# Score stage of a graph layer: where the source scores are added and when edge numbers are widened

### Which function is being tuned?

```python
h = (x @ W.T).reshape(n, H, D)                    # H = 8 heads, D = 32
h_src, h_dst = h[src], h[dst]
alpha = einsum('ehd,hd->eh', h_src, a_src) + einsum('ehd,hd->eh', h_dst, a_dst)
enc = relu(edge_attr @ edge_W.T + edge_b).reshape(-1, H, D)
alpha = alpha + sum(enc * h_dst, axis=-1)
...
attn = softmax of leaky_relu(alpha) over the edges of one dst
out = segment_sum(h_src * attn[..., None], dst)
```

### What does the change do?

The source scores no longer go through the product buffer: `pr` has one extra column per head (target) instead of two, and VectorE adds the source scores of a whole block to the block's sums, one unit after the block's last reduction; the block's sums go into `al` one unit after that. The addition of the extra tiles moves one unit later. The dst numbers of a block and of its extra tiles lie beside each other in one table and come by one transfer with a semaphore of its own; the other three loads of a block have another, for which TensorE waits. Widening is spread: the extra part and the first quarter in units 7 and 9 of the block before, the others in units 1, 3 and 5 of the block itself. The gather semaphores are allocated once for the whole kernel.

```diff
+            act.dma_start(t["d_loc"][:, 0:G * W].rearrange("w (k n) -> w k n", n=W), loc8[:, :, :]).then_inc(laid, 16)
+            act.dma_start(t["d_loc"][:, G * W:(G + 1) * W], xloc8[:, :]).then_inc(laid, 16)
...
-        pr = f.sb("pr", [P, 2, 2, H, D + 2])
+        pr = f.sb("pr", [P, 2, 2, H, D + 1])
...
-        LOADED = 5 * 16
+        LOADED = 3 * 16
...
-                sp.dma_start(dl8[:, b, 0:BW], t["d_loc"][None, bass.ds(i * BW, BW)].broadcast_to([P, BW])).then_inc(dl_in[b], 16)
-                sp.dma_start(dl8[:, b, BW:BW + W], t["d_xloc"][None, bass.ds(i * W, W)].broadcast_to([P, W])).then_inc(dl_in[b], 16)
+                sp.dma_start(dl8[:, b, :], t["d_loc"][bass.ds(i, 1), :].broadcast_to([P, BW + W])).then_inc(dl_in[b], 16)
...
-                o, d, k = (redx, D + 1, n) if n < XU else (red, D + 2, n - XU)
+                o, k = (redx, n) if n < XU else (red, n - XU)
...
+            def add_source(i, u, turn):
+                dve.wait_ge(as_s, turn * (U * GP // GG) + ((u + 1) * GP - 1) // GG + 1)
+                dve.wait_ge(red_s, i * UN + UN)
+                o = red[:, u % 2, :]
+                nc.vector.tensor_tensor(o, o, asr[:, bass.ds(i * (GP * H), GP * H)], ALU.add).then_inc(src_s, 1)
+
             def add_block(i, u):
-                dve.wait_ge(red_s, i * UN + UN)
+                dve.wait_ge(src_s, i + 1)
...
                         if since(i, 1):
                             reduce(UN - 1, m - 1, 1 - v, u - 1)
-                            add_block(i - 1, u - 1)
                     else:
                         if n == XU + 1 and since(i, 1):
                             dve.wait_ge(add_s, i * 2 + 1)
                         reduce(n - 1, m - 1, 1 - v, u)
-                        if n == XU:
+                        if n == 1 and since(i, 1):
+                            add_source(i - 1, (u - 1) % U, turn - (1 if u == 0 else 0))
+                        if n == 2 and since(i, 1):
+                            add_block(i - 1, u - 1)
+                        if n == XU + 1:
                             add_extra(i, u)
...
-                    act.wait_ge(dl_in[b], LOADED * (turn * (U // 2)) + LOADED * (u // 2 + 1))
+                    act.wait_ge(dl_in[b], 16 * (turn * (U // 2)) + 16 * (u // 2 + 1))
...
-                        act.wait_ge(as_s, turn * (U * GP // GG) + ((u + 1) * GP - 1) // GG + 1)
                     relu(m, v)
-                    if n >= XU:
-                        origin(n, m, v, i)
                     if n or since(i, 1):
                         target(m - 1, 1 - v)
-                    if n >= UN - BS - 1 and (not isinstance(i, int) or i + 1 < NBL):
-                        widen(i + 1, (u + 1) % U, turn + (u + 1) // U, n - (UN - BS - 1) - 1)
+                    if n >= UN - 3 and n % 2 and (not isinstance(i, int) or i + 1 < NBL):
+                        widen(i + 1, (u + 1) % U, turn + (u + 1) // U, n // 2 - UN // 2 + 1)
+                    if n < 2 * BS - 2 and n % 2:
+                        widen(i, u, turn, n // 2 + 1)
...
-                pe.wait_ge(dl_in[b], LOADED * (turn * (U // 2)) + LOADED * (u // 2 + 1))
+                pe.wait_ge(ea_in[b], LOADED * (turn * (U // 2)) + LOADED * (u // 2 + 1))
```

More of the change, by code:

```diff
@@ L273, in _ @@
             act.wait_ge(loc_s, 2)
-            act.dma_start(t["d_loc"].rearrange("(w k n) -> w k n", w=NW, n=W), loc8[:, :, :]).then_inc(laid, 16)
+            act.dma_start(t["d_loc"][:, 0:G * W].rearrange("w (k n) -> w k n", n=W), loc8[:, :, :]).then_inc(laid, 16)
             act.wait_ge(xloc_s, 1)
-            act.dma_start(t["d_xloc"].rearrange("(w n) -> w n", n=W), xloc8[:, :]).then_inc(laid, 16)
+            act.dma_start(t["d_loc"][:, G * W:(G + 1) * W], xloc8[:, :]).then_inc(laid, 16)
             act.wait_ge(laid, 48)
@@ L735, in mixer @@
         off_link, as_s = f.sem("off_link"), f.sem("as")
-        ring_in, gat, kept = f.sems("ring_in", GM), f.sems("gat", GM), f.sems("kept", GM)
+        ring_in, gat, kept = f.sems("ring_in", GM), r.mix_gat, f.sems("kept", GM)
         block = f.block()
@@ L1117, in edge_scores @@
         p_hd = f.ps("p_hd", [P, 2, 2, 512])
[L1118 to L1121, removed]
+        hw_in, dl_in, ea_in = f.sems("hw_in", BS), f.sems("dl_in", 2), f.sems("ea_in", 2)
+        gat, kept, ring_in = r.score_gat, f.sems("kept", RB), f.sems("ring_in", RB)
+        (w_in, mt_s, enc_s, hd_s, rel_s, pr_s, ad_s, as_s, red_s, add_s, wide_s, src_s) = (
+            f.sem(s) for s in ("w_in", "mt", "enc", "hd", "rel", "pr", "ad", "as", "red", "add", "wide", "src"))
         block = f.block()
-        LOADED = 5 * 16
+        LOADED = 3 * 16
         def due(u):
@@ L1146, in load @@
             def load(i, b):
-                sp.dma_start(dl8[:, b, 0:BW], t["d_loc"][None, bass.ds(i * BW, BW)].broadcast_to([P, BW])).then_inc(dl_in[b], 16)
-                sp.dma_start(dl8[:, b, BW:BW + W], t["d_xloc"][None, bass.ds(i * W, W)].broadcast_to([P, W])).then_inc(dl_in[b], 16)
+                sp.dma_start(dl8[:, b, :], t["d_loc"][bass.ds(i, 1), :].broadcast_to([P, BW + W])).then_inc(dl_in[b], 16)
                 thrice = lambda o, n: t["d_ea"][None, :, bass.ds(o, n)].broadcast_to([3, 3 * EF, n])
-                sp.dma_start(ea[:, b, 0:BW], thrice(i * BW, BW)).then_inc(dl_in[b], 16)
+                sp.dma_start(ea[:, b, 0:BW], thrice(i * BW, BW)).then_inc(ea_in[b], 16)
                 e = sp.value_load(ph.num[0:1, bass.ds(i, 1)], min_val=0, max_val=T // GT - 1)
-                sp.dma_start(ea[:, b, BW:BW + W], thrice(e * W, W)).then_inc(dl_in[b], 16)
-                sp.dma_start(hwx[:, b, :, :], rows(t["d_hw"], i).rearrange("p (a c) -> p a c", a=3)).then_inc(dl_in[b], 16)
+                sp.dma_start(ea[:, b, BW:BW + W], thrice(e * W, W)).then_inc(ea_in[b], 16)
+                sp.dma_start(hwx[:, b, :, :], rows(t["d_hw"], i).rearrange("p (a c) -> p a c", a=3)).then_inc(ea_in[b], 16)
             def spill(g, q, turn):
@@ L1226, in reduce @@
                 dve.wait_ge(ad_s, m + 1)
-                o, d, k = (redx, D + 1, n) if n < XU else (red, D + 2, n - XU)
+                o, k = (redx, n) if n < XU else (red, n - XU)
                 nc.vector.tensor_reduce(o[:, u % 2, k * 2 * H:(k + 1) * 2 * H],
-                                        pr[:, v, :, :, 0:d].rearrange("p k h d -> p (k h) d"), AX.X, ALU.add).then_inc(red_s, 1)
+                                        pr[:, v, :, :, :].rearrange("p k h d -> p (k h) d"), AX.X, ALU.add).then_inc(red_s, 1)
             def add_extra(i, u):
@@ L1268, in _ @@
             reduce(UN - 1, last * UN + UN - 1, (UN - 1) % 2, last)
+            add_source(last, U - 1, NBL // U - 1)
             add_block(last, last)
@@ L1283, in target @@
                 nc.scalar.copy(pr[:, v, :, :, D:D + 1].rearrange("p k h o -> p k (h o)"), p_hd[:, v, :, 0:H]).then_inc(ad_s, 1)
[L1285 to L1289, removed]
             def keep(g, q, turn):
@@ L1314, in body @@
                             keep(turn * GU + q, q, turn)
-                        act.wait_ge(as_s, turn * (U * GP // GG) + ((u + 1) * GP - 1) // GG + 1)
                     relu(m, v)
-                    if n >= XU:
-                        origin(n, m, v, i)
                     if n or since(i, 1):
                         target(m - 1, 1 - v)
-                    if n >= UN - BS - 1 and (not isinstance(i, int) or i + 1 < NBL):
-                        widen(i + 1, (u + 1) % U, turn + (u + 1) // U, n - (UN - BS - 1) - 1)
-            for j in range(-1, BS):
+                    if n >= UN - 3 and n % 2 and (not isinstance(i, int) or i + 1 < NBL):
+                        widen(i + 1, (u + 1) % U, turn + (u + 1) // U, n // 2 - UN // 2 + 1)
+                    if n < 2 * BS - 2 and n % 2:
+                        widen(i, u, turn, n // 2 + 1)
+            for j in (-1, 0):
                 widen(0, 0, 0, j)
@@ L2048, in gps_layer @@
         r.hold, r.pool_hold = f.sem("hold"), f.sem("pool_hold")
-        r.xrow_in = f.sem("xrow_in")
+        r.xrow_in, r.mix_gat, r.score_gat = f.sem("xrow_in"), f.sems("mix_gat", GM), f.sems("score_gat", RB)
         r.power = f.sb("power", [P, 2, BL])
@@ L2143 @@
         aps[name] = nc.dram_tensor(name, shape, BF16).ap()
-    for name, size, kind in (("d_loc", EP, U8), ("d_w0", T // GT, I32), ("d_num", NX, I32), ("d_xloc", NX * GT * P, U8)):
+    for name, size, kind in (("d_w0", T // GT, I32), ("d_num", NX, I32)):
         aps[name] = nc.dram_tensor(name, [size], kind).ap()
+    aps["d_loc"] = nc.dram_tensor("d_loc", [NX, (GP + GT) * P], U8).ap()
     aps["d_start"] = nc.dram_tensor("d_start", [T // GT], I32).ap()
```

### What does the profiler show before the change?

The page is one execution under the profiler, slowest core; times in us unless marked ns, Lnnn a source line. Parts: engine busy times, 40 slices in busy tenths (PEclk is TensorE's granted clock), DMA queues, the critical chain, the costliest instruction groups (busy, mean ns, idle before and its releaser), DMA issues. The chain is left out here.

```text
span 5000.7 us, 93503 instructions
## 1 busy us (share of the span) xinstructions
PE 3958.7 (79%) x19772; PEld 2715.2 (54%) x19772; DVE 3891.2 (78%) x8220; ACT 1757.0 (35%) x5393; POOL 2040.0 (41%) x2276
## 2 busy tenths in 40 slices
PE   5999567658777777778777358888888877799999
PEld 4666455534333334333343135666666657688888
DVE  5666577768888888888888889999999999344444
ACT  3444112236666666565665330000000002222222
POOL 3555577767676767675766000000000016122222
PEclk8999788878888888887888569999999995799999
DMA  4555788779898989897989137666655544211111
GB/s 153 194 194 201 235 301 289 264 239 309 274 300 265 305 260 319 261 304 255 313 275 302 58 90 210 208 200 192 184 174 168 165 138 150 70 38 38 38 38 36
DMA packets 463891, 1000.88 MB, mean 200 GB/s; under 512 B 86402, under 2 KB 308158, under 8 KB 463206
## 3 DMA queue, kind: packets, MB, share of 16 engines
q1 hardware_dynamic: 387714, 785.22, 47.1%
q0 software_dynamic: 75312, 212.14, 14.7%
q10 hardware_dynamic: 564, 0.26, 0.0%
HBM read 670.18 MB, written 327.22 MB: 199 GB/s over the span
## 5 line engine op out<-in xcount | busy, mean ns | idle before, releaser
L1196 POOL DMA_INDIRECT edge_ex<-d_h,score_sring x1225 | 1164.2, 950 | 533.8 <-issue 509.0
L1631 PE MATMUL sum_p_o<-sum_x,sum_mm 128*128 128x264 f32 x3936 | 998.5, 397 | 176.0 <-DVE sum_x L1601 149.5
L1357 PE MATMUL score_p_hd<-score_hw,score_mt 128*128 128x264 bf16 x4704 | 796.5, 315 | 326.5 <-ACT score_pr L1283 322.2
L1631 PEld LDWEIGHTS sum_p_o<-sum_x,sum_mm 128*128 128x128 f32 x3936 | 709.4, 190 | 465.1 <-issue 368.0
L1221 DVE TENSOR_TENSOR score_pr<-score_rel,score_p_hd 128x512 f32<-128x512 f32 x980 | 671.4, 685 | 196.4 <-PE score_p_hd L1357 88.0
L1357 PEld LDWEIGHTS score_p_hd<-score_hw,score_mt 128*128 128x128 bf16 x4704 | 445.5, 108 | 646.3 <-ACT score_pr L1283 325.3
L1740 POOL TENSOR_TENSOR acc_acc<-acc_acc,edge_ex 128x256 f32 (+1 forms) x98 | 78.9, 836 | 1369.0 <-DVE acc_acc L1698 1369.0
L1277 ACT ACTIVATE score_rel<-score_p_enc 128x512 f32<-128x512 f32 x980 | 586.3, 598 | 134.7 <-PE score_p_enc L1346 122.0
L1601 DVE TENSOR_TENSOR sum_x<-sum_hg,edge_ex 128x1024 f32 x492 | 599.6, 1219 | 4.0 <-SPq L1559 2.1
L1228 DVE TENSOR_REDUCE score_red<-score_pr 128x16 f32<-128x544 f32 x784 | 558.0, 712 | 0.4
L1616 ACT COPY sum_x<-edge_ex 128x32 f32 x492 | 107.1, 218 | 1062.8 <-PE sum_p_o L1631 1061.2
(11 more groups left out here) (257 smaller groups left out, 5484.3 us busy)
## 6 DMA issues: line engine op xcount, KB each, us to landing
sum_hg<-d_g SPq DMA_DIRECT2D x392, 528.0 KB, 3.7
d_g<-edge_ex SPq DMA_DIRECT2D x217, 924.0 KB, 10.2
score_hw<-d_hw SPq DMA_DIRECT2D x392, 198.0 KB
score_dl<-d_loc SPq DMA_DIRECT2D x98, 256.0 KB
edge_ex<-d_h,score_sring POOLq DMA_INDIRECT x1225
d_hw<-node_hsp SPq DMA_DIRECT2D x14, 1386.0 KB, 6.8
score_hwx<-d_hw SPq DMA_DIRECT2D x98, 198.0 KB
node_x<-in_x SPq DMA_DIRECT2D x16, 896.0 KB, 5.9
```

What stands on the lines that cost most here:

```text
L1196: nc.gpsimd.indirect_dma_start(hg[:, k, j, :], None, t["d_h"][:, :], bass.IndirectOffsetOnAxis(sring[:, k, j:j + 1], 0)).then_inc(gat[k], 16)
L1357: last = nc.tensor.matmul(p_hd[:, v, k, 0:CX], mt[:, z, e:e + P], table, start=(part == 0), stop=(part == 2))
L1631: last = nc.tensor.matmul(p_o[:, u, 0:CX], mm[:, v, k, :], x[:, v, k, :], start=(k == 0), stop=(k == GT - 1))
```

### How fast was the old version?

| what | value |
|---|---|
| median of 3 runs | 4990.4 us (4982.13 to 4993.89) |
| profiled execution | 5001.99 us, its span 5000.7 us |
| busy: TensorE, VectorE, ScalarE, GpSimd | 79%, 78%, 35%, 41% of the span |
| score stage, first to last gather product (L1357) | 1068.3 to 2762.2 us |
| relu (L1277), multiply (L1221) | 980 each, mean 598 and 685 ns |
| copy of source scores (L1288) | 784, mean 219 ns |
| widening (L1308) | 490, mean 620 ns |

### What was expected?

VectorE was taken to bound the score stage; waits removed and a shorter reduction, less the new add, gave net 55 us per 600 us, 155 over the stage. A little over half, 85 us, was kept: 4905 us, range 4840 to 4970.

### Did it help?

Change in run time: -0.98%.

The changed kernel took 4940.7 us, median of four runs (4937.27 to 4944.82), beside 4991.9 us for the kernel before in four runs: a ratio of 0.9902 (95% interval 0.9884 to 0.9919), 51 us less. The profiled execution has a span of 4936.7 us, 64 us under that of before. All of it comes from the score stage: from the clearing of `al` to VectorE's first instruction of the next stage it took 1711 us before (1054.1 to 2765.4) and 1643 us after (1056.0 to 2699.2), 68 us less.

What follows compares the result with a forecast made beforehand.

Steps and rivals of the forecast that it cites:

- the term for ScalarE's wait on the loads: Score stage, VectorE before the multiply: its wait for ScalarE's relu goes wholly, 23.2 us in 600 us.
- the terms for TensorE's product and for the two additions: Score stage, VectorE's waits per 600 us: half of 30.4 us for the product goes, and the additions' 8.1 and 12.4.
- The widening waits for the last of five loads: Score stage, ScalarE: the widening waits 30.5 us in 600 us for the last load; afterwards for one load only.
- The two units' delay: Score stage, ScalarE: the widening waits for its one load two units later; no size of its own.
- The copy of source scores holds up the target copy, for which TensorE waits: Score stage, ScalarE: source copy waits 77.3 us for a reduction, delaying TensorE's next product; removal saves half of 30.4 us.
- TensorE's lower clock: Score stage: clock at 0.87 of full, so in part of the stage TensorE and not VectorE sets the pace.
- Both adds lose their bubble: Score stage, VectorE: both adds move one unit away from their reduction, saving 8.1 and 12.4 us in 600 us.
- The reduction and the new add: Score stage, VectorE, 600 us: shorter reduction saves 6 of 195.7 us; new add costs 296 ns times 35, 10 us.
- GpSimd's gathers have to be done in the same stage: Score stage, GpSimd: gathers, 400.6 us busy in 600 us with gaps between issues, limit the gain.
- The cut of the sum to a little over half: Whole score stage: 85 us kept of the 155 us sum, because of DMA load, TensorE's clock and the gathers.
- The forecast's 432.8 us for VectorE's multiplies and reductions: Score stage: VectorE bounds it, its multiplies and reductions alone busy 432.8 of 600 us.

### Why was the prediction right, and what it got wrong?

The forecast was 4905 us with a range of 4840 to 4970: a sum of 155 us saved, of which it kept 85. The time is 4940.7 us, 51 us less than before. The direction and the range held and the likeliest time was 36 us too low. Of the sum, the term for ScalarE's wait on the loads held in kind; the terms for TensorE's product and for the two additions, 101 of the 155 us, did not come for the reason given. (A block has ten units, 0 to 9; below, "unit 6" with a time is the time from the multiply of unit 5 to that of unit 6, summed over the 98 blocks, and so for the others.)

- **Main cause: the dst numbers' own semaphore.** Before, ScalarE's widening waited for all five loads of a block on one semaphore, and so for the last to land: 113.1 us in the stage, 24.8 of them at its start. The relu for the next unit stood behind it. With nothing of the two halves of the change but a separate semaphore for the dst numbers the kernel took 0.9907 of the time before (two transfers kept) or 0.9905 (one transfer); the whole change took 0.9902. By the semaphore alone unit 6 fell from 228.8 to 161.5 us and the widening's wait to 20.6 us, all of it at the start of the stage. The joined table and the gather semaphores allocated once were in these kernels too; with them and the source scores moved, but one semaphore for all five loads, unit 6 was still 207.0 us.
- **"The widening waits for the last of five loads": right.** The forecast took away all of VectorE's wait for the relu, 66 us over the stage; the 73.9 us of that wait went, though 30 came back under another name (below). The two units' delay, which it named beside it, brought nothing that can be measured (0.9905 without, 0.9902 with).
- **"The copy of source scores holds up the target copy, for which TensorE waits": this step failed.** The forecast took away half of VectorE's wait for TensorE's product on the strength of it. With the source scores moved and the loads as before, the kernel took 0.9967. TensorE did wait less for the target copy, 268.1 us instead of 383.0, but VectorE waited 88.8 us for the product, as before (88.0). In the kernel before all of those 88.0 us stand before multiplies whose products took over 1.15 us (246 of 980 units), mostly 1.5 us where other units' took 0.85; a stretch of such products has a granted clock of 0.50, the lower level. So this wait came with TensorE's lower clock, which the forecast had named only as a limit on the gain; some 315 of the 383.0 us stand before short products, where VectorE did not wait for the product. After the whole change the wait was 56.6 us and 196 units had such long products; with the semaphore alone it was 81.2 and 68.8 us with 221 and 176 of them. No run shows why there were fewer, so these 31 us are not shown to come from the source copies. On top of the semaphore the source-score half of the change moved the ratio by less than its interval.
- **"Both adds lose their bubble": right for one, wrong for the other.** Over the stage 58 us were to go. The block's addition lost its 16.0 us. The extras' addition went from 32.3 to 50.6 us of idle time (45.9 and 4.7), because its wait is no longer the reduction's end but the read of its place from a table into a register: with the read taken out this gap was gone, and unit 4 fell from 226.1 to 168.1 us. The read (TENSOR_LOAD in the trace) took 0.99 us at the median after the change, 0.31 before. The Trainium skill ("DMA: Bandwidth & Descriptors", section "Latency and other measured facts") gives `tensor_load` a floor of about 600 ns; this trace does not agree, its shortest such read took 0.30 us.
- **The reduction and the new add: right.** The reduction of 784 pairs went from 558.0 to 544.9 us, 13 us less where 17 were forecast (6 in 600 us); the new add takes 284 ns, 28 us in 98 blocks, as forecast.
- **"GpSimd's gathers have to be done in the same stage": right, and it took part of the gain back.** Each gather holds GpSimd 0.95 us and comes 0.30 us after the one before, so 1225 of them need 1531 us of the 1615 us between the first and the last after the change. ScalarE waited 6.7 us for gathered rows before, 40.3 us after, 96.4 us with the register read gone too. With six of the seven gathers of each group the kernel took 0.9795. The trace shows how they come to be late. In each of the 14 waits of over 0.5 us ahead of the stage's last group, GpSimd had issued the group's seven gathers back to back, 0.30 us apart, and ScalarE's copy began 2.5 to 5.2 us after the last of them; over all groups the copy begins 12.7 us after the last gather at the median, 17.3 before the change. So the rows were late because they were issued late. In every turn of 14 blocks ScalarE takes 25 groups, all in 13 of the blocks. At 1.25 us a gather 25 groups need 219 us; 13 blocks take 225 us before and 216 after, worked out from the sums of the intervals (1692.9 and 1625.6 us for 98 blocks). GpSimd can't make up for it in the block without copies, because the gathered rows have no more than five buffers (five, not two as between the other engines): at the start of the later turns it stands idle, up to 8.2 us at a time, and goes on 10 to 12 us after ScalarE's copy of the group five back. This is read from the trace; no run spreads the copies over all 14 blocks.

So the sum of 155 us for the stage comes out like this from the waits: 44 us instead of 66 for the relu (73.9 gone, but 30 of them back before the multiply as "issue", 1.0 to 31.0, of which 27.7 stand at unit 2, behind ScalarE's copy of late gathers); 31 instead of 43 for TensorE (88.0 to 56.6); 2 us lost instead of 58 won for the two additions; 13 instead of 17 for the reduction; 28 to be paid. That is 58 us, beside 67 us measured between the first and the last multiply. The cut of the sum to a little over half, made for the clock and the gathers, was needed, but the largest miss was the additions, 60 us, for which it was not made: that the time still fell inside the range is in part luck. (The forecast's 432.8 us for VectorE's multiplies and reductions leave out the reductions of the extra tiles, 48.6 us in the same 600; the sum doesn't use them.)

One stall behind a gather, that of the stage's last group, timeline of the kernel after:

```profile
2679.10 0.35 DVE L1212 TENSOR_SCALAR score_mt<-score_dl,all_jcol 128x512 bf16<-128x512 bf16 x1
...
2683.67 0.24 ACT L1301 COPY scores_asr<-edge_ex 128x56 f32<-128x56 f32 x1 [5.87 <-DMA edge_ex<-d_h,score_sring]
2683.82 0.59 ACT L1288 ACTIVATE score_rel<-score_p_enc 128x512 f32<-128x512 f32 x1
...
2684.49 0.69 DVE L1220 TENSOR_TENSOR score_pr<-score_rel,score_p_hd 128x512 f32<-128x512 f32 x1 [5.04 <-issue]
```

VectorE's idle time is put down to "issue" here, but the relu that it needs stands behind ScalarE's copy of gathered scores, which waited 5.87 us. The gathers' own pace, the same kernel on GpSimd:

```profile
2072.36 0.95 POOL L1195 DMA_INDIRECT edge_ex<-d_h,score_sring  x1 [0.30 <-issue]
2073.61 0.95 POOL L1195 DMA_INDIRECT edge_ex<-d_h,score_sring  x1 [0.30 <-issue]
```

What stays open: why there were fewer units at the lower clock after the change, why the register read takes longer in its new place, and what the source-score half is worth by itself. With the source scores moved and the loads as before the kernel took 0.9967, and on top of the separate semaphore they brought nothing that can be measured. Against the kernel in which only the loads and the widening are changed (0.9902 too) the whole change saves 61 us in units 1 and 3 and pays 73 us in unit 4, where the register read stands; but no run moves the source scores and leaves the extras' addition where it was, and the difference of the two kernels is within their intervals.

### What carries over to other kernels?

Give data that is needed first a semaphore of its own: one semaphore for a batch of loads makes the consumer of the first wait for the last, and on an engine that takes its work in order everything behind waits too. Read such a stall where it ends (VectorE's 73.9 us before the multiply), not only where an engine is named: the wait of ScalarE's source copies, 224.9 us in the page before, was gone in the kernel with the source scores moved and the loads as before, and that kernel was a third of a per cent faster. When work moves to the engine that bounds a stage, look at what goes with it (here a register read for which the moved addition now waits), and at which resource is next: here the gathers, at 1531 us of a stage of 1643.

### What did the runs show of the hardware?

- A register read on VectorE (98 of them, one a block) is not steady: 0.30 to 0.86 us before the change, median 0.31, and 0.30 to 1.46 us after, median 0.99. The addition that needs the value started 0.56 us or more after the read's end. So the gap before it ran from none to 1.3 us after, while before, behind the end of the reduction that the addition itself waited for, it was at most 0.5 us. The new place is not the whole reason: with the semaphore alone, and the addition where it was, the gap reached 1.3 us too, though its sum stayed at 36.6 us.
- The six products of a unit take 0.85 us on TensorE in most units and 1.50 us in a stretch with a granted clock of 0.50; there a unit comes every 1.97 us and VectorE waits up to 0.66 us in each.
- A small addition can vanish in a pause that is there in any case. VectorE's 128x128 addition of a block's sums has a mean of 282 ns. Where a multiply stands right behind a reduction, VectorE pauses 0.13 us between them at the median (unit 5); with the addition between the two, each starts before the one ahead of it has ended. It costs nothing that can be seen: the times from one multiply to the next that end at unit 3, with the addition, sum to 146.0 us over the 98 blocks, those that end at unit 5, with none, to 146.5.
